# Attention and routed experts in one kernel: slot clearings ahead of the first batch, an own row buffer for the last, paired tails, squares on another engine

## The chip, the cores and the metric

One core of a Trainium2 chip runs the whole program. The metric is the time of one execution on the device in microseconds (us), the median of several executions.

## What is computed

32 images become 36 patch embeddings each; with a class token and 128 text tokens every sequence has S = 165 tokens of width D = 192. Attention with 8 heads, each as wide as the model, and then a mixture of 8 experts (two of them per token, a limit of 1650 tokens for each expert) are added to the stream. Everything is in float32. From the reference, cut:

```python
h = concatenate([patches(x) @ W.T + b with class token, txt]) # 32 x 165 x 192
# attention on layernorm(h)
qkv = x @ W_qkv + b_qkv                        # 192 -> 3 * 8 * 192
attn = softmax(einsum('bhqd,bhkd->bhqk', q, k)) / sqrt(192)
h = h + (attn @ v).reshape(b, n, 8 * 192) @ W_proj + b_proj
# experts on layernorm(h): xf, 5280 tokens
probs = softmax(xf @ gate_w.T)
top_p, top_i = top_k(probs, 2);  w = top_p / sum(top_p)
pos = running number of the token within its expert; keep = pos < 1650
buf[expert, pos] = xf                          # rows that stay free are 0
z = 2 * buf * rsqrt(mean((2 * buf) ** 2) + 1e-6) * norm_w
y = buf + (silu(g) * u) @ w2                   # g, u = split(z @ w13)
h = h + sum over the two choices of w * y[expert, pos]
```

## The kernel before

Every float32 operand is split into a rounded high part and a low rest (names with `_h` and `_l`), so that a product is four or five passes on PE. The two parts of what PE leaves in PSUM are made by two engines: ACT writes the high part, and DVE subtracts it from the bank to get the low part. A head has 192 columns: 128 in a "main" tile and 64 in a "tail".

**Stage 1** (0 to about 90 us) embeds the patches and splits the weights of q, k and v (ACT `third_high`, DVE `third_low`). **Stage 3** (1723 us to the end) computes the experts from `slot_rows`, a table in DRAM with one row for each place of each expert.

**Stage 2** lies between them and runs one sequence per turn. A part "before" makes q, k, v of sequence 0; turn 0 is "first", turns 1 to 30 are "mid", turn 31 is "last". Turn i holds the attention of sequence i, the q, k and v of sequence i+1, and, of sequence i-1, the second layer norm, the choice of experts and the scatter of its rows to `slot_rows`. Each engine has its order written out in a function `turn()` of its own: a loop over s = 2 to 10, in which group s of the eight groups of scores, group s-2 of the transposed probabilities and group s-3 of the product with v are dealt with, and after it the "tail end" of the turn with q (4 chunks of two heads), k (4 chunks) and the last v. What each engine does there, in words:

- PE: `scores`, `probs_turn` (transposes into the one bank `probs_t_bank`, which it may overwrite only when DVE's `probs_t_l`, L1342 and L1343, has emptied it), `pv`, `v_product`, `zt` and `gate` for sequence i-1, `project`, and at the end `counting` and `qk`. After k it does half of `project(1)` and then the first scores of the next turn, which wait for the last low part of k.
- DVE: `maxes` (L1331), `probs_t_l`, `invs`, `o_low`, `v_low`; the choice of experts in small steps, `choose_likelihood`, `choose_most(0)`, `choose_first(0)`, `choose_most(1)`, `choose_first(1)`, `choose_weights`; `ln2_squares` (L1383), `ln1_stat` for sequence i+2, `qk_low`, `route_counts`, `route_slots`.
- ACT: `exps` (L994), `probs_t_h`, `o_high`, `zt_evac`, `v_evac`, `qk_high`. In turn 0 it also issues the eight `clear_slots` (L1016), one in each of s = 2 to 9, and one `clear_out` (L1019): DMAs that write zeros into `slot_rows` and behind the output. The scatters of turn 1 wait for all nine (`slots_cleared`).
- POOL: `normed` (L806, L807: the probabilities times 1/sum), `ln2_scale`, `residual`, `rms_scale`, then the first layer norm of sequence i+2 (`ln1_start`, `ln1_apply`), `rank` and `scatter` (four indirect DMAs, L783) of sequence i-1.
- SP queues the loads and stores (tokens, v through DRAM, doubled halves of q and o).

PE's results of stage 2 but for scores and transposed probabilities go to a ring of GB = 5 PSUM banks. The class `Uses` lists in which order the banks are used; a bank is free again when ACT (`ring_act`) and DVE (`ring_dve`) have counted it. The rows of sequence i-1 to be scattered stand in `z_row`, one buffer; `ln2_apply(i)` writes it and waits until the scatter of the sequence before has read it (`rows_scattered`).

The evacuation of a chunk of q or k is, on each of the two engines, one instruction for the two mains (ACT L962, DVE L1232, 128x165x2) and one for each of the two tails (ACT L963 and L964, DVE L1237, 64x165).

## Time and profile before

| | us |
|---|---|
| median of 3 runs | 2191.11 |
| lowest, highest | 2191.01, 2192.65 |
| the profiled execution, its own time | 2189.47 |
| its span | 2187.70 |
| PE busy in the span | 1977.0 (90%) |
| DVE busy | 1606.8 (73%) |
| POOL busy | 1222.8 (56%) |
| ACT busy | 1188.7 (54%) |

The mean granted clock of TensorE over the span was 0.968 of full speed. Busy shares are means over stages of very different kind: the turns of stage 2 take some 1600 us and are cut in the rows below by the time at which each turn's `maxes` of group 0 begins. "idle before <-X" in a row is the time for which the engine had nothing to run, and what released it.

### The profile page before, as it was taken

The page shows a single profiled execution, that of the slowest core. Times are in us where ns is not written, and L with a number is a line of the kernel's source. Part 1 is how long each engine was busy: PE and PEld are TensorE (multiplying, and loading weights), DVE is VectorE, ACT ScalarE, POOL GpSimd, SP SyncE. Part 2 cuts the span into 40 slices and gives each one's busy share as a digit, 9 for nine tenths or more (in the row PEclk, how much of TensorE's full clock was granted, in tenths as well). Part 3 has the DMA queues.
Part 4 walks back from the last instruction along what each step waited for, and adds up shares of the span by engine and source line. Part 5 has one row for each costly group of instructions (what it writes and reads, how often), then busy time and mean ns, then how long its engine had stood idle before and what let it go on. Part 6 is the DMA issues. An engine that isn't in the chain of part 4 may idle for free.

```text
span 2187.7 us, 59387 instructions
## 1 busy us (share of the span) xinstructions
PE 1977.0 (90%) x17550; PEld 1877.8 (86%) x17550; DVE 1606.8 (73%) x5773; ACT 1188.7 (54%) x3994; POOL 1222.8 (56%) x2823
## 2 busy tenths in 40 slices
PE   3378999999999999999999999999997599999997
PEld 3367898999989899998989999899996499999997
DVE  3444888888888888888888888888876477777774
ACT  2343666566566656656665665666564255555553
POOL 0221666666666666666666666666656245555444
PEclk9686999999999999999999999999999699999999
DMA  9467444544454454444445544544453244444432
GB/s 201 85 193 202 127 124 118 135 123 114 116 135 117 118 136 125 114 115 132 121 118 132 130 112 115 132 122 118 128 132 83 57 76 75 74 74 74 74 48 25
DMA packets 306911, 248.89 MB, mean 114 GB/s; under 512 B 87010, under 2 KB 299585, under 8 KB 306801
## 3 DMA queue, kind: packets, MB, share of 16 engines
q1 hardware_dynamic: 249788, 217.03, 38.6%
q0 software_dynamic: 41984, 19.26, 6.7%
q10 hardware_dynamic: 15093, 12.03, 2.0%
q8 instruction: 23, 0.38, 0.1%
q14 instruction: 23, 0.19, 0.0%
HBM read 121.13 MB, written 108.18 MB: 105 GB/s over the span
## 4 chain that ended last, share of the span: by engine, by line
PE 33%; POOL 30%; issue 23%; DVE 5%; ACT 3%; DMA 3%; POOLq 2%; SPq 0%; ACTq 0%; DVEq 0%
PE bank L1609 29%; POOL slot_rows L783 8%; POOL probs_n L807 4%; POOL probs_n L806 3%; POOL tick L685 2%; PE bank L1774 2%; POOL rs L727 2%; ACT probs L994 2%; DMA bias_raw<-in_L_attn_b_qkv 1%; POOL x_norm L745 1%; PE bank L1907 1%; POOL x_norm L746 1%; POOL rms L753 1%; POOLq L479 1%; POOL out_rows L888 1%
## 5 line engine op out<-in xcount | busy, mean ns | idle before, releaser
L806 POOL TENSOR_TENSOR probs_n<-probs,row_inv 83x128 f32<-83x128 f32 x512 | 207.8, 406 | 245.3 <-DVE row_inv L1336 244.2
L994 ACT ACTIVATE probs<-bank,neg_max 83x165 f32<-83x165 f32 x512 | 197.9, 391 | 192.2 <-DVE neg_max L1331 189.5
L888 POOL DMA_INDIRECT out_rows<-y_out,token_i x128 | 205.6, 1607 | 86.6 <-issue 74.9
L783 POOL DMA_INDIRECT slot_rows<-z_row,slot_i x128 | 220.6, 1724 | 40.3 <-issue 37.3
L1609 PE MATMUL bank<-xt_h,wq_h 128*128 128x166 f32 x768 | 213.3, 278 | 2.0 <-DVE o_l L1352 2.0
L1609 PE MATMUL bank<-xt_l,wq_hb 128*128 128x166 f32 x768 | 213.4, 278 | 0.0
L1609 PE MATMUL bank<-xt_h,wq_l 128*128 128x166 f32 x768 | 213.2, 278 | 0.0
L1609 PE MATMUL bank<-xt_h,wq_hl 128*128 128x166 f32 x768 | 213.1, 278 | 0.0
L1774 PE MATMUL bank<-ident,probs_n 83*128 83x83 f32 x1024 | 142.5, 249 | 77.0 <-DVE pt_h L1343 54.3
L1609 PE MATMUL bank<-xt_l,wq_h 128*128 128x166 f32 x768 | 212.0, 276 | 0.0
L807 POOL TENSOR_TENSOR probs_n<-probs,row_inv 83x126 f32<-83x126 f32 x512 | 211.2, 413 | 0.0
L685 POOL TENSOR_TENSOR tick<-tick 1x1 f32<-1x1 f32 x350 | 75.4, 226 | 238.3 <-DVE y_out L1559 150.5
L1774 PEld LDWEIGHTS bank<-ident,probs_n 83*128 83x128 f32 x1024 | 95.4, 142 | 120.4 <-POOL probs_n L807 49.0
L1000 ACT CAST pt_h<-bank 128x332 fp32r<-128x332 f32 x256 | 112.3, 439 | 150.4 <-PE bank L1774 115.8
L979 ACT ACTIVATE v_out<-bank 96x384 fp32r<-96x384 f32 (+1 forms) x256 | 126.2, 493 | 120.7 <-PE bank L1609 111.4
L1609 PE MATMUL bank<-zst_h,up_w 128*128 128x416 f32 x512 | 185.0, 361 | 2.6 <-DVE zst_l L1535 2.6
L1609 PE MATMUL bank<-zst_l,up_w 128*128 128x416 f32 x512 | 180.4, 352 | 0.0
L1245 DVE SCALAR_TENSOR_TENSOR v_out<-bank,v_out 96x384 fp32r<-96x384 f32 (+1 forms) x256 | 139.7, 546 | 43.8 <-ACT v_out L979 40.6
L1609 PEld LDWEIGHTS bank<-xt_h,wq_h 128*128 128x128 f32 x768 | 148.9, 194 | 2.9 <-DVE o_l L1352 2.1
L1351 DVE TENSOR_TENSOR o_l<-bank,o_h 128x84 fp32r<-128x84 f32 (+7 forms) x480 | 115.8, 241 | 46.2 <-ACT o_h L1011 35.5
L1609 PEld LDWEIGHTS bank<-xt_h,wq_hl 128*128 128x128 f32 x768 | 149.2, 194 | 0.0
L1609 PEld LDWEIGHTS bank<-xt_l,wq_hb 128*128 128x128 f32 x768 | 149.2, 194 | 0.0
(257 smaller groups left out, 8140.8 us busy)
## 6 DMA issues: line engine op xcount, KB each, us to landing
v_rows<-v_out SPq DMA_DIRECT2D x128, 288.0 KB, 2.6
v_rows<-v_out SPq DMA_DIRECT2D x128, 240.0 KB, 3.5
v_h<-v_rows SPq DMA_DIRECT2D x64, 384.0 KB
v_l<-v_rows SPq DMA_DIRECT2D x64, 384.0 KB
v_rest<-v_rows SPq DMA_DIRECT2D x192, 126.0 KB
q_h<-q_h SPq DMA_DIRECT2D x32, 330.0 KB, 3.5
slot_rows<-empty_row ACTq DMA_DIRECT2D x8, 1313.0 KB
zs_in<-slot_rows SPq DMA_DIRECT2D x32, 328.2 KB
```

Source lines behind the costliest of these rows:

```text
L685: wait = carried(pool, 0, lambda to: nc.gpsimd.tensor_tensor(to, tick[0:1, 0:1], tick[0:1, 0:1], ALU.add))
L783: pool.indirect_dma_start(out=slot_rows, out_offset=bass.IndirectOffsetOnAxis(ap=slot_i[0:m, t, k:k + 1], axis=0), in_=z_row[0:m, t, :], i ...
L806: nc.gpsimd.tensor_tensor(probs_n[:, g % 2, t, 0:KEYS], main, inv.to_broadcast([T0, KEYS]), ALU.mult)
L807: nc.gpsimd.tensor_tensor(thrice, rest.unsqueeze(1).to_broadcast([T0, 3, REST]), inv.unsqueeze(2).to_broadcast([T0, 3, REST]), ALU.mult).t ...
L888: pool.indirect_dma_start(out=out, out_offset=bass.IndirectOffsetOnAxis(ap=token_i[:, c, t:t + 1], axis=0), in_=y_out[:, c % 2, t, :], in_ ...
L979: nc.scalar.activation(v_out[0:m, n % V_SLOTS, 0, :], src[0:m, 0:2 * D], ACT.Copy, scale=float(D) ** -0.5).then_inc(ring_act, 1)
L994: nc.scalar.activation(probs[:, g % 3, t, 0:S], src[:, t, 0:S], ACT.Exp, bias=neg_max[:, g, t:t + 1], accum_out=row_sum[:, g, t:t + 1]).th ...
L1000: nc.scalar.copy(pt2_h[:, g % 2, :, 0:SP], src).then_inc(probs_t_high, 1)
L1245: nc.vector.scalar_tensor_tensor(low, src[0:m, 0:2 * D], float(D) ** -0.5, high.bitcast(F32), ALU.mult, ALU.subtract).then_inc(ring_dve, 1)
L1351: nc.vector.tensor_tensor(o_l[:, js, s_], main[:, i_, :], o_h[:, 0, js, s_].bitcast(F32), ALU.subtract)
L1609: last = nc.tensor.matmul(dst, lhs, rhs, start=start and n == 0, stop=stop and n == len(pairs) - 1)
L1774: last = nc.tensor.transpose(probs_t_bank[:, part * SP + t * T0:part * SP + (t + 1) * T0], probs_n[:, g % 2, t, part * KEYS:(part + 1) * K ...
```

## The change

1. **Clearings.** ACT issues five `clear_slots` before the part "before", after it has waited for the tokens of sequences 0 and 1 (`h_loaded`). The other three stand at s = 3, 5 and 7 of turn 0, `clear_out` at s = 9.
2. **The last sequence's rows** get a buffer of their own, `z_last` (`z_of(b)`). `ln2_apply(31)` waits for no scatter; `route_slots(31)` does. POOL computes `ln2_scale(31)` between rank and scatter of sequence 30.
3. **Paired tails.** The columns of the weights and the bias are laid out so (`pieces`) that the tails of two chunks in two neighbouring banks hold heads that belong side by side. `tail_banks` is a view over both banks, and each engine takes the four tails of a pair of chunks with two instructions of 64x165x2 where there were four of 64x165. ACT's tails wait for DVE's main of the chunk before (`main_low`), and the bank of an even chunk is counted free together with that of the odd one. Chunk 6 of v moves from s = 10 to between q and k, on all engines.
4. **Squares** of the second layer norm are made by ACT (`squares`, in s = 5 between `zt_evac` and `v_evac`), two instructions, and no longer by DVE at the end of s = 4.
5. **Order on DVE, PE and POOL.** The experts' choice comes one step earlier (`choose_most(0)` in s = 7, `choose_first(1)` and the weights in s = 9); `ln1_stat(i+2)` moves from s = 8 to after chunk 1 of q; `route_counts` and PE's `counting` come ahead of q; `route_slots` stands after chunk 1 of q. POOL does rank and scatter of sequence i-1 before the layer norm of i+2. `project(1)` puts 28 instead of 26 of its passes ahead of the next turn's scores.
6. Stage 1 has one more small DMA for the bias and a few more instructions in `third_high` and `third_low`, since a piece with tails is now two.

```diff
...
+EARLY_CLEARS = 5
...
-            uses += routing[2:] if follows else []
-            uses += q[1:] + k + v[7:] if leads else []
-            return uses + y[1:]
+                uses += [v[s - 4]] if 4 <= s < 10 and leads else []
+            if not leads:
+                return uses + routing[2:] + y[1:]
+            return uses + (routing[2:] if follows else []) + q + v[6:7] + k + v[7:] + y[1:]
 
         self.lists = {
...
-            return [(both(dst[:, :, 0:256]), src[:, :, :, 0:128]), (both(dst[:, :, 256:]), src[:, :, :, 128:D])]
+            four = lambda t: t.rearrange("p (g b) c -> p g b c", b=2)
+            tails_ = src.rearrange("p n k d -> p (n k) d").rearrange("p (g h b) d -> p g h b d", h=2, b=2)
+            return [(both(dst[:, :, 0:256]), src[:, :, :, 0:128])] + [
+                (four(dst)[:, :, b, 256:].rearrange("p g (h d) -> p g h d", h=2), tails_[:, :, :, b, 128:D]) for b in range(2)]
...
+
+        def z_of(b):
+
+            return z_last if isinstance(b, int) and b == LAST else z_row
...
+
+        def tail_banks(part, kind, n):
+
+            begin = {"before": 0, "first": uses.size("before")}.get(part, uses.size("before") + uses.size("first"))
+            first = (begin + uses.lists[part].index((kind, n - 1))) % GB
+            assert first + 1 < GB
+            return ring_banks[:, first:first + 2, 2 * SP:2 * SP + S].rearrange("p k s -> p s k")
...
+                store_v(part, i, 5)
                 double_o(i, part, 1)
                 double_q(i, part)
-                store_v(part, i, 7)
+                store_v(part, i, 6, 7)
 
             sp.wait_ge(stage1_done, 4)
...
+                if follows:
+                    rank(i - 1)
+                    if part == "last":
+                        ln2_scale(i)
+                    scatter(i - 1)
                 if two_follow:
                     ln1_start(i + 2)
                     step(rs_polish(0), carry=True)
                     for t in range(2):
                         ln1_apply(t)
-                if follows:
-                    rank(i - 1)
-                    scatter(i - 1)
                 return step.n
 
...
                 src = use(part, i, (kind, n))
-                src = src[:, 0:3 * SP].rearrange("p (k s) -> p k s", k=3)
+                src = src[:, 0:2 * SP].rearrange("p (k s) -> p s k", k=2)
                 main, pair = (q_h[:, 0, :], q_h[:, 1, :]) if kind == "q" else (k_h, k_hl)
-                r = pair[:, 0:ROWS].rearrange("p (s j) -> p j s", j=HEADS)
-                pairs = main[:, 0:ROWS].rearrange("p (s j) -> p s j", j=HEADS)
-                nc.scalar.copy(pairs[:, :, 2 * n:2 * n + 2], src[:, 0:2, 0:S].rearrange("p k s -> p s k"))
-                nc.scalar.copy(r[0:64, 2 * n, :], src[0:64, 2, 0:S])
-                nc.scalar.copy(r[0:64, 2 * n + 1, :], src[64:128, 2, 0:S]).then_inc(ring_act, 1)
+                by_token = lambda t: t[:, 0:ROWS].rearrange("p (s j) -> p s j", j=HEADS)
+                last = nc.scalar.copy(by_token(main)[:, :, 2 * n:2 * n + 2], src[:, 0:S, :])
+                if n % 2:
+                    a.wait_ge(main_low, (0 if part == "before" else i * 4 + 4) + 2 * (kind == "k") + n // 2 + 1)
+                    ends = tail_banks(part, kind, n)
+                    for half in range(2):
+                        js = slice(2 * (n - 1) + 2 * half, 2 * (n - 1) + 2 * half + 2)
+                        last = nc.scalar.copy(by_token(pair)[0:64, :, js], ends[64 * half:64 * half + 64])
+                last.then_inc(ring_act, 1)
 
...
+            def squares(b):
+                a.wait_ge(z_ready, b + 1)
+                for t in range(2):
+                    nc.scalar.activation(square[:, t, :], z_of(b)[:, t, 0:D], ACT.Square,
+                                         accum_out=rms[:, 0, t:t + 1]).then_inc(z_squares, 1)
...
                 for s in STEPS:
-                    if part == "first" and s - 2 < E:
-                        clear_slots(s - 2)
-                    if part == "first" and s == HEADS + 2:
+                    if part == "first" and s in (3, 5, 7):
+                        clear_slots(EARLY_CLEARS + (s - 3) // 2)
+                    if part == "first" and s == 9:
                         clear_out()
...
                     if s == 5 and follows:
                         zt_evac(part, i, i - 1)
-                    if s >= 4 and leads:
+                        squares(i - 1)
+                    if 4 <= s < 10 and leads:
                         v_evac(i, part, i + 1, s - 4)
                 if leads:
-                    for kind in "qk":
-                        for n in range(4):
-                            qk_high(i, part, kind, n)
+                    for n in range(4):
+                        qk_high(i, part, "q", n)
+                    v_evac(i, part, i + 1, 6)
+                    for n in range(4):
+                        qk_high(i, part, "k", n)
                     v_evac(i, part, i + 1, 7)
 
             a.wait_ge(pads_ready, 2)
             a.wait_ge(const_ready, 11)
+            a.wait_ge(h_loaded, 32)
+            for e in range(EARLY_CLEARS):
+                clear_slots(e)
             xt_high(0, "before", 0)
             for n in range(4):
...
             def qk_low(i, part, kind, n):
                 src = use(part, i, (kind, n))
-                src = src[:, 0:3 * SP].rearrange("p (k s) -> p k s", k=3)
+                src = src[:, 0:2 * SP].rearrange("p (k s) -> p s k", k=2)
                 hm, lm, pair = (q_h[:, 0, :], q_l, q_h[:, 1, :]) if kind == "q" else (k_h, k_l, k_hl)
-                by_chunk = lambda t: t[:, 0:ROWS].rearrange("p (s j) -> p j s", j=HEADS)
+                by_token = lambda t: t[:, 0:ROWS].rearrange("p (s j) -> p s j", j=HEADS)
                 js = slice(2 * n, 2 * n + 2)
-                by_token = lambda t: t[:, 0:ROWS].rearrange("p (s j) -> p s j", j=HEADS)[:, :, js]
-                nc.vector.tensor_tensor(by_token(lm), src[:, 0:2, 0:S].rearrange("p k s -> p s k"), by_token(hm).bitcast(F32), ALU.subtract)
-                r = by_chunk(pair)
-                for k in range(2):
-                    j = 2 * n + k
-                    dst = by_chunk(q_l1)[0:64, j, :] if kind == "q" else r[64:128, j, :]
-                    last = nc.vector.tensor_tensor(dst, src[64 * k:64 * k + 64, 2, 0:S], r[0:64, j, :].bitcast(F32), ALU.subtract)
-                last.then_inc(ring_dve, 1)
+                last = nc.vector.tensor_tensor(by_token(lm)[:, :, js], src[:, 0:S, :], by_token(hm)[:, :, js].bitcast(F32), ALU.subtract)
+                if n % 2 == 0:
+                    last.then_inc(main_low, 1)
+                else:
+                    ends = tail_banks(part, kind, n)
+                    for half in range(2):
+                        js = slice(2 * (n - 1) + 2 * half, 2 * (n - 1) + 2 * half + 2)
+                        dst = by_token(q_l1)[0:64, :, js] if kind == "q" else by_token(pair)[64:128, :, js]
+                        last = nc.vector.tensor_tensor(dst, ends[64 * half:64 * half + 64], by_token(pair)[0:64, :, js].bitcast(F32), ALU.subtract)
+                    last.then_inc(ring_dve, 2)
 
...
 
             def route_slots(b):
                 v.wait_ge(slots_ranked, b + 1)
+                if z_of(b) is z_last:
+                    v.wait_ge(rows_scattered, 64 * LAST)
...
-                if not earliest:
+                if not earliest and z_of(i) is z_row:
                     v.wait_ge(rows_scattered, i * 64)
                 for t in range(2):
...
                             choose_likelihood(i - 1)
+                            choose_most(0)
                         if s == 8:
-                            choose_most(0)
                             choose_first(0)
+                            choose_most(1)
                         if s == 9:
-                            choose_most(1)
-                        if s == 10:
...
-                    if s >= 4 and leads:
+                    if 4 <= s < 10 and leads:
                         v_low(i, part, s - 4)
-                    if s == 8 and two_follow:
-                        ln1_stat(i + 2)
-                    if s == 4 and follows:
-                        ln2_squares(i - 1)
-                if leads:
-                    qk_low(i, part, "q", 0)
                 if follows:
                     route_counts(part, i, i - 1)
                 if leads:
+                    qk_low(i, part, "q", 0)
                     qk_low(i, part, "q", 1)
-                    qk_low(i, part, "q", 2)
+                if two_follow:
+                    ln1_stat(i + 2)
                 if follows:
                     route_slots(i - 1)
                 if leads:
...
-                    passes(dst[0:m, 0:D], pairs[:26], stop=False)
+                    passes(dst[0:m, 0:D], pairs[:28], stop=False)
                     between()
...
                         gate(part, i, i - 1)
                     if s == 9:
                         project(i, part, 0)
-                    if s >= 4 and leads:
+                    if 4 <= s < 10 and leads:
                         v_product(i, part, s - 4)
-                if leads:
-                    qk(i, part, "q", 0)
                 if follows:
                     counting(part, i, i - 1)
                 if not leads:
                     project(i, part, 1)
                     return
-                for n in range(1, 4):
+                for n in range(4):
...
```

DVE in a mid turn, s = 8, before. L1286 to L1288 are `choose_likelihood`, L1351 and L1352 `o_low`, L1245 `v_low`, L1342 and L1343 `probs_t_l` of group 6, L1293 to L1296 `choose_most(0)`:

```order
L1286 TENSOR_REDUCE r<-rt 83x2
L1287 RECIPROCAL r<-r 83x2
L1288 TENSOR_TENSOR rt<-rt,r 83x16
L1351 TENSOR_TENSOR o_l<-bank,o_h 128x4x21
L1352 TENSOR_TENSOR o_l<-bank,o_h 64x4x21
L1351 TENSOR_TENSOR o_l<-bank,o_h 128x4x21
L1352 TENSOR_TENSOR o_l<-bank,o_h 64x4x21
L1245 SCALAR_TENSOR_TENSOR v_out<-bank,v_out 96x384
L1342 TENSOR_TENSOR pt_l<-bank,pt_h 128x166
L1343 SCALAR_TENSOR_TENSOR pt_h<-pt_h,low_rows,bank 128x166
L1293 TENSOR_REDUCE r<-rt 83x2
L1294 TENSOR_TENSOR rt<-rt,r 83x16
L1296 TENSOR_TENSOR rt<-rt,expert_no 83x16
```

The same place now. `choose_most(0)` (L1335 to L1338) has `o_low`, `v_low` and `probs_t_l` (L1386, L1387) behind it:

```order
L1328 TENSOR_REDUCE r<-rt 83x2
L1329 RECIPROCAL r<-r 83x2
L1330 TENSOR_TENSOR rt<-rt,r 83x16
L1335 TENSOR_REDUCE r<-rt 83x2
L1336 TENSOR_TENSOR rt<-rt,r 83x16
L1338 TENSOR_TENSOR rt<-rt,expert_no 83x16
L1395 TENSOR_TENSOR o_l<-ring_banks,o_h 128x4x21
L1396 TENSOR_TENSOR o_l<-ring_banks,o_h 64x4x21
L1395 TENSOR_TENSOR o_l<-ring_banks,o_h 128x4x21
L1396 TENSOR_TENSOR o_l<-ring_banks,o_h 64x4x21
L1287 SCALAR_TENSOR_TENSOR v_out<-ring_banks,v_out 96x384
L1386 TENSOR_TENSOR pt_l<-bank,pt_h 128x166
L1387 SCALAR_TENSOR_TENSOR pt_h<-pt_h,low_rows,bank 128x166
```

So DVE comes to `probs_t_l` of group 6 three instructions later than before, and no longer after them.

POOL at the end of a mid turn, before: L745 and L746 are `ln1_apply`, L763 to L773 `rank`, L783 `scatter`:

```order
L745 TENSOR_SCALAR x_norm<-h_in,neg_mean,rs 83x192
L746 TENSOR_SCALAR x_norm<-h_in,neg_mean,rs 83x64
L763 TENSOR_TENSOR rt<-counts,base 83x16
L764 TENSOR_TENSOR base<-base,counts 83x8
...
L772 TENSOR_TENSOR rt<-rt,dump_row 83x16
L773 TENSOR_TENSOR slot_of<-rt 83x2x8
L783 DMA slot_rows<-z_row,slot_i 13644x202 x4
L864 UNCONDITIONAL_BRANCH
L864 ISA
L802 ISA
L806 TENSOR_TENSOR probs_n<-probs,row_inv 83x128
```

Now rank (to L793) and scatter (L803) stand first, the layer norm (L760 to L766) last, ahead of the loop's branch and `normed(0)` (L826):

```order
L793 TENSOR_TENSOR slot_of<-rt 83x2x8
L803 DMA slot_rows<-z_row,slot_i 13644x202 x4
L760 TENSOR_SCALAR neg_mean<-mean_var 83x2
L746 TENSOR_SCALAR rs<-mean_var 83x2
L747 TENSOR_TENSOR rs<-rs,minus_half 83x2
...
L765 TENSOR_SCALAR x_norm<-h_in,neg_mean,rs 83x192
L766 TENSOR_SCALAR x_norm<-h_in,neg_mean,rs 83x64
L765 TENSOR_SCALAR x_norm<-h_in,neg_mean,rs 83x192
L766 TENSOR_SCALAR x_norm<-h_in,neg_mean,rs 83x64
L886 UNCONDITIONAL_BRANCH
L886 ISA
L822 ISA
L826 TENSOR_TENSOR probs_n<-probs,row_inv 83x128
```

The eleven instructions of the layer norm have changed places with rank and scatter.

ACT ahead of the part "before" issues the five clearings (L1047) now, where nothing stood between the constant and `xt_high` (L993):

```order
L969 COPY minus_half<-minus_half 1x1
L1047 DMA slot_rows<-empty_row 104x16x202 x5
L993 CAST xt_h<-ring_banks 128x2x165
L1004 ACTIVATE v_out<-ring_banks 96x384 x4
L982 CAST q_h<-ring_banks 128x165x2 x2
L988 CAST q_h<-ring_banks 64x165x2 x2
L982 CAST q_h<-ring_banks 128x165x2 x2
L988 CAST q_h<-ring_banks 64x165x2 x2
```

`q_h` shows the new form of the evacuations: two mains (128x165x2), then two tails for both (64x165x2).

## Rows read from the trace of the kernel before

**Rows 1.** Windows of turn 0 and a mid turn; columns as the first row names them.
```profile
core 0: us, PE busy (x) PEld busy (x) DVE busy (x) ACT busy (x) POOL busy (x), PEclk, DMA share, GB/s
134.79:215.02 80.23, 58.53 (x399) 55.06 (x400) 31.98 (x111) 27.52 (x103) 16.34 (x44) 0.72 0.80 221
...
815.02:862.95 47.93, 46.07 (x439) 43.62 (x438) 39.16 (x154) 28.96 (x106) 31.34 (x82) 1.00 0.48 123
```

**Rows 2.** Timeline, PE, mid turn: start us, us, engine, line, op, tile, count.
```profile
841.95 0.36 PE L1774 MATMUL bank<-ident,probs_n 83*128 83x83 f32 x2 [0.29 <-POOL probs_n L807]
...
861.21 0.36 PE L1774 MATMUL bank<-ident,probs_n 83*128 83x83 f32 x2 [0.62 <-DVE pt_h L1343]
```

**Rows 3.** The clearings as a tile (ns min/median/max), and ACT's and DVE's timeline.
```profile
L1016 ACTq DMA_DIRECT2D slot_rows<-empty_row x8: 632/6558/8557, 136.8 to 177.9; - x8
...
105.95 0.44 ACT L968 CAST xt_h<-bank 128x330 fp32r<-128x330 f32 x1 [19.60 <-PE bank L1714]
...
99.08 0.07 DVE L1452 MEMSET rt<- 83x16 f32 x1 [7.87 <-POOL z_row L847]
```

**Rows 4.** Window within turn 0 in which a clearing alone is under way.
```profile
148.00:150.00 2.00, 0.00 (x0) 0.00 (x0) 0.00 (x0) 0.03 (x1) 0.00 (x0) 1.00 0.92 303
```

**Rows 5.** Timeline, ACT's queue, the first two clearings.
```profile
136.81 0.63 ACTq L1016 DMA_DIRECT2D slot_rows<-empty_row  x1
...
138.90 1.41 ACTq L1016 DMA_DIRECT2D slot_rows<-empty_row  x1
```

**Rows 6.** Timelines of DVE and POOL behind the last turn.
```profile
1686.56 0.24 DVE L1255 BATCH_NORM_AGGREGATE mean_var<-stats 83x2 f32<-83x6 f32 x2
...
1693.52 0.23 POOL L726 TENSOR_SCALAR rs<-mean_var 83x2 f32<-83x2 f32 x1
...
1696.68 0.67 DVE L1259 TENSOR_SCALAR z_row<-h_mid,mean_var,rs 83x192 f32<-83x192 f32 x2 [9.88 <-DMA slot_rows<-z_row,slot_i]
```

**Rows 7.** Timeline, DVE, the same mid turn.
```profile
849.72 0.34 DVE L1383 CUSTOM_DVE_ANT_0 square<-z_row 83x192 f32<-83x192 f32 x1
...
850.46 0.49 DVE L1331 TENSOR_REDUCE neg_max<-bank 83x2 f32<-83x330 f32 x1
...
853.14 0.55 DVE L1245 SCALAR_TENSOR_TENSOR v_out<-bank,v_out 96x384 fp32r<-96x384 f32 x1
...
860.71 0.37 DVE L1343 SCALAR_TENSOR_TENSOR pt_h<-pt_h,low_rows,bank 128x166 fp32r<-128x166 f32 x1
861.00 0.16 DVE L1293 TENSOR_REDUCE r<-rt 83x2 f32<-83x16 f32 x1
...
861.61 0.17 DVE L1301 TENSOR_REDUCE r<-rt 83x2 f32<-83x16 f32 x1
...
868.16 0.18 DVE L1302 TENSOR_TENSOR rt<-expert_of_real,r 83x16 f32<-83x16 f32 x1
868.38 0.42 DVE L1309 TENSOR_TENSOR r<-r 83x2 f32<-83x2 f32 x1
```

**Rows 8.** ACT's ACTIVATE of 192 columns in stage 3: ns min/median/max.
```profile
L1099 ACT ACTIVATE zs_in<-zs_in x128: 437/441/469, 1744.5 to 2166.3; 104x192 f32<-104x192 f32 x128
```

**Rows 9.** Timeline, POOL, mid turns.
```profile
830.41 2.11 POOL L783 DMA_INDIRECT slot_rows<-z_row,slot_i  x1 [0.53 <-issue]
...
836.82 1.40 POOL L783 DMA_INDIRECT slot_rows<-z_row,slot_i  x1 [0.30 <-issue]
840.42 0.40 POOL L806 TENSOR_TENSOR probs_n<-probs,row_inv 83x128 f32<-83x128 f32 x1 [2.20 <-DVE row_inv L1336]
...
864.41 0.18 POOL L685 TENSOR_TENSOR tick<-tick 1x1 f32<-1x1 f32 x1 [1.75 <-DVE mean_var L1255]
...
868.78 0.41 POOL L746 TENSOR_SCALAR x_norm<-h_in,neg_mean,rs 83x64 f32<-83x64 f32 x1
873.38 0.21 POOL L763 TENSOR_TENSOR rt<-counts,base 83x16 f32<-83x16 f32 x1 [4.20 <-DVE r L1320]
```

**Rows 10.** DVE's evacuations of q and k, tails and mains: ns min/median/max.
```profile
L1237 DVE TENSOR_TENSOR k_hl<-bank,k_hl x256: 451/482/515, 124.1 to 1651.6; 64x165 fp32r<-64x165 f32 x128
...
L1232 DVE TENSOR_TENSOR k_l<-bank,k_h x128: 501/509/541, 123.5 to 1650.6; 128x330 fp32r<-128x330 f32 x128
```

81 lines of the change are left out of this document (41 added, 40 removed).

## The prediction

> **What bounds the kernel now.** I read the busy time by windows first. A mid turn [rows 1] takes 47.93 us, of which PE is busy 46.07 at the full clock (1.00, the 2.4 GHz level); DVE has 39.16, POOL 31.34, ACT 28.96. So the turns are PE's, and the only things that lengthen one are the waits ahead of PE. Then PE's timeline in that turn [rows 2]: I found four waits over 0.25 us, 1.8 us together; the two shown are those that the change reaches. One is for POOL's normalised probabilities at the start of the turn (0.29), the other for DVE's `pt_h` in s = 9 (0.62): PE may not transpose group 7 before DVE has emptied the bank of group 6. Work taken from DVE, ACT or POOL elsewhere in the turn gives PE nothing; work put ahead of these two gives a longer turn at once.
>
> Turn 0 is another matter: 80.23 us with PE busy for 58.53 at a granted clock of 0.72 of full, DMA engines 0.80 busy [rows 1]. Its ACT issues the nine clearings, and they don't return at once: their spread is 0.63 to 8.56 us, median 6.56 [rows 3]. The first two are taken in 0.63 and 1.41 us [rows 5], then the queue is full, and each further one holds ACT until an older one has drained. After the last turn, POOL, DVE and PE are idle in turn over a serial chain [rows 6]. Everything is set against the profiled execution's 2189.47 us; the median of the runs is 2191.11, 1.6 above, and I add the sum to the median.
>
> **Stage 1.** One more small DMA and some five smaller splits on the ACT and DVE chain: +1.0, between 0 and 2.5 (five times 0.5, the length of an instruction of that size in rows 10).
>
> **Five clearings ahead of "before".** ACT turns x into its high part at 105.95, for which it had been idle since long before (19.60); it was free for the clearings from 99.1, when DVE had its last pads (row at 99.08) [rows 3]. Two go at 0.63 and 1.41. Each of the other three waits for one to drain. A clearing is 1313 KB; at the 303 GB/s of the window 148:150, where nothing else ran [rows 4], it takes 4.44 us, and the median of those beside other traffic was 6.56 [rows 3]. ACT is then free at 114.5 or at 120.8. I take 116, near the lower end, since as yet nothing but this moves: **+10** (ends +8.5 and +15), all of it on the path, for nothing of the part "before" gets by without ACT's `xt_h`. The Trainium skill (DMA: Bandwidth & Descriptors, Specifications) states about 358 GB/s for the HBM of one core. By that a clearing would take an estimated 3.8 us and the term would be about 8; the 303 GB/s of the window stays below it, and decides.
>
> **Turn 0.** Without blocks it is a mid turn without the work for a sequence before it. A mid turn is 47.93; the three clearings and `clear_out` that are left stand two steps apart, some 7 us, and 4.44 to 6.56 drain one. I take 48.5: **-31.7**. Ends: 45.3 (a mid turn without 2.6 of zt, gate and counting) and 56 (one block of 7.4, the last clearing). The clock then doesn't fall either, as PE doesn't rest: it fell after ACT's blocks had left PE idle [rows 1].
>
> **Last sequence.** Its statistics were ready at 1686.8, `ln2_scale` began at 1693.52 behind the scatter of sequence 30, `ln2_apply` at 1696.68 after an idle 9.88 [rows 6]. Now rank is followed by `ln2_scale` at once: it starts when the scatter used to start, 1685.9 or when the statistics are there, so 6.7 to 7.6 earlier; and the wait for the scatter (8 us) falls under the routing chain, which is longer. **-7.5**, ends -5 and -9; +0.6 in that turn for the same moves as below.
>
> **Mid turns, DVE.** `choose_most(0)` ran from 861.00 to 861.61, behind `pt_h` of group 6; now it stands ahead of it [rows 7]. DVE came to that `pt_h` without idle time and PE was waiting for it [rows 2], so +0.61. It could be hidden only if DVE reached s = 8 earlier.
>
> Squares: on DVE they ran from 849.72 until `maxes` of group 5 at 850.46, 0.74 us [rows 7], and ACT's exponentials of group 5 waited for that. On ACT the nearest row is an ACTIVATE of 192 columns between SBUF buffers, 441 ns [rows 8]; two of them, pitched a little under that, each with a read of its accumulator, I put at 0.93. They come ahead of ACT's `v_evac(1)`, whose low part DVE took at 853.14 without idle time, right ahead of `maxes` of group 6 [rows 7]. Pulled forward by 0.74 and pushed back by 0.93, that is +0.19; the ends are -0.74 (only the gain arrives) and +0.93 (only the loss). Together **+0.80** a turn. The Trainium skill (SBUF — State Buffer, Who interferes with whom) says that a DVE instruction with two SBUF inputs and a GpSimd one that reads SBUF block each other. `choose_most(0)` has two such and now lies where POOL normalises group 7; L1309, of two columns, took 0.42 beside POOL's `x_norm` where its neighbours took 0.17 to 0.18 [rows 7], which agrees. By that the step would cost up to 0.5 a turn more, some 15 us over all.
>
> **Mid turns, POOL.** Before: the scatter ended at 838.22 (836.82 + 1.40), and POOL then idled 2.20 us before `normed(0)` at 840.42 [rows 9]. The layer norm lay at 864.41 to 869.19, long ahead of need. In the turn before, rank began at 825.45 (873.38 - 47.93) and the scatter's first DMA at 830.41 [rows 9]: 3.8 us of rank, 1.2 for DVE's slots. Now the counts come ahead of q, and rank starts at 869.5 (a chunk of q and of counting sooner than 873.38). The slots are there at 875.4 (DVE has two chunks of q and `ln1_stat` between), the scatter of 7.8 us (830.41 to 838.22) runs 876.2 to 884.0, and the layer norm's 4.8 us behind it end at 888.8. `normed(0)` was due at 888.35 (840.42 + 47.93). So **+0.5** a turn on PE's wait at the turn's start; ends 0 and +1.5 (DVE's slots one chunk of q late, or the loop's branch, now straight ahead of `normed(0)`, with the 0.5 to 2.2 us by which the gap bounds it). Turn 1 has no such scatter ahead of it. Growth: 0.80 for turn 1, 1.30 for 29 turns: **+38.5**.
>
> **Paired tails.** A tail of 64x165 takes 482 ns where a main of 128x330 takes 509 [rows 10]. So the length hardly follows the elements, and 64x330 should take about 0.5: four tails become two, 1 us less per pair on both engines, 4 us a turn. All of it is beside PE's 1.66 us per chunk of q and k, which DVE and ACT kept up with before: 0. The even bank comes free one chunk later, and with five banks this costs nothing, as two chunks are still ahead. v6 moved, 28 passes for 26, the counts: order alone, the same PE work: 0. If this cover fails, the last low part of k is late and the next turn's first scores wait.
>
> **Sum:** 1.0 + 10 - 31.7 - 7.5 + 38.5 + 0.6 = **+10.9**; 2191.1 + 10.9 = **2202.0**. The gains come once (-27.6 net), the growth 30 times. They balance at 0.92 a turn; 0.2% (4.4 us, about what a measurement of this kernel can tell from no change) is 0.15 a turn either way, so below 0.77 it is faster and above 1.07 slower.
>
> **Rivals.**
> 1. *The moves are hidden and the kernel is faster.* DVE's load in the steps falls by 0.74 and by v6's evacuation; if that carries through the loop of `maxes`, exponentials and `row_inv`, DVE is early in s = 8 by as much as `choose_most(0)` costs, and POOL is done by 888.35. For it: PE has no wait between 849.8 and 861.2 in my reading, so DVE may gain there. Against: ACT's squares lie in the same loop. Growth 0 gives 2191.1 - 27.6 = 2163.5; with 0.2 a turn 2169.5. Deciding point: growth under 0.77.
> 2. *Paired tails cost by the element.* Then two tails of 330 columns cost 0.96 each, nothing is saved, and the work of a pair comes at its end: k3's low part is 1 to 1.7 us later each turn. 31 x 1.7 = 53, so 2255. Against it: [rows 10].
> 3. *The clearings cost more than they free.* ACT is held to 120.8 and the rest blocks turn 0 once or twice more (56 to 60): the one-time gain is some 16 and not 27.6, which with the growth gives 2213.
> 4. *Only a part of the growth comes,* one of the two at 0.5 to 0.8: from 2191.1 - 27.6 + 24 = 2187.5 (0.8 a turn) on: about the same as before.
>
> **Chances.** The forecast (growth over 1.07, one-time terms as worked out) 0.42; rival 1 0.33; rival 2 0.06; rival 3 0.07; rival 4 0.12. Faster is rival 1 alone: 0.33. Same: rival 4, 0.12, and 0.02 of the forecast's edge: 0.14. Slower: 0.53. Cases of both signs hold most of the chance; the likeliest's own range is 2195 to 2218. The whole range runs from 2168 (rival 1 with 0.15 a turn) to 2220 (rival 3 with its ends); out of it are rival 2 and the far ends of rival 1.
>
> **What would show it.** In the profile after: turn 0 near 48.5 us with a clock near 1.00; ACT's `xt_h` of sequence 0 near 116; a mid turn of 49.2; PE's wait for `pt_h` in s = 9 at 1.2 to 1.4 and that for `probs_n` at the turn's start near 0.8; tails of 64x165x2 near 0.5 us; two squares on ACT of 0.93; from the last `maxes` to the end of the scatter of sequence 31 7.5 us less. The prediction is wrong if a mid turn is under 48.7 us, or if turn 0 is over 56.

## The result, and the profile after

| | before | changed |
|---|---|---|
| median, us | 2191.06 | 2223.99 |
| lowest to highest, 4 runs | 2190.99 to 2192.65 | 2214.41 to 2229.93 |
| the profiled execution's span, us | 2187.70 | 2227.50 |

The changed kernel takes 1.0144 of the time before, with a 95% interval of 1.0101 to 1.0188: 33 us slower. Its four runs span 15 us, those of the kernel before 1.7; but 19 later runs of the kernel before lie between 2182.58 and 2197.97, so it scatters as much. The profiled execution is the slowest of the four, 2229.93.

I cut both traces at the first `maxes` of every turn. The last column runs from the start of turn 31 to the end of the span. The row of growth holds the differences, and the row under it what the prediction had for them:

| | start of turn 0 | turn 0 | turns 1 to 30 | mid turn | turn 31 to the end |
|---|---|---|---|---|---|
| before | 134.79 | 80.23 | 1438.3 | 47.94 | 534.4 |
| changed | 158.18 | 66.86 | 1475.1 | 49.20 | 527.3 |
| growth | +23.4 | -13.4 | +36.9 | +1.26 | -7.1 |
| forecast | +11.0 | -31.7 | +38.5 | +1.30 | -6.9 |

The windows of turn 0 and of a mid turn, with columns as in [rows 1] (whose own mid row, 815 to 863, starts in the middle of a turn; it is one period long, and a turn cut at its `maxes`, 790.50 to 838.42, has the same sums within 0.1 us):

```profile
158.18:225.04 66.86, 46.20 (x401) 44.03 (x402) 29.45 (x102) 26.10 (x95) 16.17 (x44) 0.85 0.62 164
913.68:962.89 49.21, 46.35 (x440) 43.72 (x439) 35.06 (x140) 27.02 (x102) 30.76 (x83) 1.00 0.47 121
```

DVE has 35.06 us of work in a mid turn and had 39.16, and PE has the same 46.3: 4 us of relief, and a turn that is 1.26 longer. So it is waits again. PE's timeline in that turn, the rows that answer to [rows 2] and one that has no counterpart before:

```profile
917.02 0.29 PE L1806 MATMUL bank<-ident,probs_n 83*128 83x83 f32 x1 [0.28 <-POOL probs_n L827]
...
936.90 0.29 PE L1806 MATMUL bank<-ident,probs_n 83*128 83x83 f32 x1 [1.26 <-DVE pt_h L1387]
...
955.05 0.34 PE L1641 MATMUL ring_banks<-xt_h,wq_h 128*128 128x166 f32 x1 [0.43 <-DVE q_l L1279]
```

The wait for `pt_h` in s = 9 went from 0.62 to 1.26. The third row is chunk 2 of k, which stands waiting for a bank. Its 0.43 is 0.6 in PE's own sequence: the chunk was due at 954.46 by the 1.66 us of a chunk and began at 955.05. 0.64 and 0.6 make 1.24, all but 0.02 of the growth. The wait for POOL at the start of the turn is what it was.

ACT's timeline ahead of turn 0, to be read beside [rows 3] and [rows 5]:

```profile
87.01 0.19 ACT L969 COPY minus_half<-minus_half 1x1 f32<-1x1 f32 x1 [0.64 <-DMA h_rows<-emb]
99.90 23.85 ACTq L1047 DMA_DIRECT2D slot_rows<-empty_row  x5
123.79 0.44 ACT L993 CAST xt_h<-ring_banks 128x330 fp32r<-128x330 f32 x1 [36.59 <-issue]
...
135.71 0.49 ACT L1004 ACTIVATE v_out<-ring_banks 96x384 fp32r<-96x384 f32 x1 [6.18 <-DMA v_rows<-v_out]
```

The five clearings held ACT for 23.85 us, and then v's stores came 6.18 us late behind their bytes. The rate at which they drain stands in the window 110:122, in which no engine computes, and more strictly in 116:124, in which the DMA queues' table has ACT's queue q10 alone:

```profile
110.00:122.00 12.00, 0.00 (x0) 0.00 (x0) 0.00 (x0) 0.00 (x0) 0.00 (x0) 0.50 0.83 234
...
DMA packets 2374, 1.90 MB, mean 238 GB/s; under 512 B 17, under 2 KB 2374, under 8 KB 2374
...
q10 hardware_dynamic: 2374, 1.90, 83.9%
```

In the first, 0.12 MB of the 2.81 are of SP's queue. 234 to 238 GB/s with the DMA engines 0.83 busy make 5.7 us for a clearing of 1313 KB. Over the whole hold, 99.9 to 123.8, q10 moved 4.97 MB: 208 GB/s, 6.5 us for a clearing. And in turn 0, PE's and POOL's longest waits:

```profile
179.50 0.99 POOL L809 TENSOR_TENSOR h_res<-h_res,proj_bias 83x384 f32<-83x384 f32 x1 [11.38 <-DMA h_res<-h_rows]
...
181.35 0.51 PE L1806 MATMUL bank<-ident,probs_n 83*128 83x83 f32 x2 [8.41 <-POOL probs_n L827]
...
201.63 0.45 PE L1641 MATMUL ring_banks<-wp_hl,o_h 128*83 128x192 f32 x1 [10.12 <-DMA o_h<-o_h]
```

Those two waits of PE, 18.5 us, are as much as the difference between 66.9 and the 48.5 that I forecast. ACT is hardly held in this turn (0.32, 0.32, 1.18 and 0.32 us for its four DMAs). What comes late are the small transfers of SP's queue that are under way beside the clearings. Two of them from issue to landing, first in this turn, then in turn 1 of the kernel before (215 to 263), which has no clearing beside them:

```profile
o_h<-o_h SPq DMA_DIRECT2D x1, 166.0 KB, 14.6
...
h_res<-h_rows SPq DMA_DIRECT2D x2, 72.0 KB, 9.2
```

```profile
o_h<-o_h SPq DMA_DIRECT2D x1, 166.0 KB, 4.4
...
h_res<-h_rows SPq DMA_DIRECT2D x2, 72.0 KB, 2.7
```

The clock is not near 1.00 either. It was 1.00 until the first of the two waits, 0.50 in the 3.7 us behind it (181.3 to 185) and 0.50 again in the 3.4 us behind the second (201.6 to 205), then 0.97.

### The profile page after: what moved, and what is told of

Same layout as the page of the kernel before. It is cut to its first block, busy times and chain, and to the rows that moved or that the text cites. A ratio compares the mean times of both kernels' runs of the same rounds, so it can differ in the third digit from the quotient of the medians.

```text
span 2227.5 us, 59003 instructions
## 1 busy us (share of the span) xinstructions
PE 1977.6 (89%) x17550; PEld 1874.9 (84%) x17550; DVE 1476.9 (66%) x5393; ACT 1127.4 (51%) x3872; POOL 1206.4 (54%) x2823
## 4 chain that ended last, share of the span: by engine, by line
PE 50%; DVE 19%; ACT 10%; issue 10%; POOL 5%; DMA 3%; ACTq 1%; SPq 0%; DVEq 0%; POOLq 0%
PE ring_banks L1641 38%; PE bank L1641 8%; ACT probs L1025 3%; DVE q_l L1279 3%; ACT q_h L988 3%; DVE neg_max L1375 2%; PE bank L1806 2%; POOL slot_rows L803 2%; DVE o_l L1396 2%; DVE v_out L1287 1%; DVE stats L1293 1%; ACT v_out L1004 1%; DMA bias_raw<-in_L_attn_b_qkv 1%; ACTq L1047 1%; DVE pt_h L1387 1%
## 5 line engine op out<-in xcount | busy, mean ns | idle before, releaser
L826 POOL TENSOR_TENSOR probs_n<-probs,row_inv 83x128 f32<-83x128 f32 x512 | 202.7, 396 | 155.3 <-DVE row_inv L1380 154.5
L803 POOL DMA_INDIRECT slot_rows<-z_row,slot_i x124 | 213.1, 1718 | 42.1 <-issue 36.6
L1641 PE MATMUL ring_banks<-xt_h,wq_h 128*128 128x166 f32 x768 | 216.1, 281 | 14.9 <-DVE q_l L1279 14.8
L1641 PE MATMUL ring_banks<-xt_l,wq_hb 128*128 128x166 f32 x768 | 213.2, 278 | 0.0
L1641 PE MATMUL ring_banks<-xt_h,wq_hl 128*128 128x166 f32 x768 | 212.9, 277 | 0.0
L1641 PE MATMUL ring_banks<-xt_h,wq_l 128*128 128x166 f32 x768 | 212.5, 277 | 0.0
L1641 PE MATMUL ring_banks<-xt_l,wq_h 128*128 128x166 f32 x768 | 211.0, 275 | 0.0
L1641 PE MATMUL ring_banks<-zst_h,up_w 128*128 128x416 f32 x512 | 184.7, 361 | 2.6 <-DVE zst_l L1567 2.6
L1641 PE MATMUL ring_banks<-zst_l,up_w 128*128 128x416 f32 x512 | 180.0, 352 | 0.0
L1641 PEld LDWEIGHTS ring_banks<-xt_h,wq_h 128*128 128x128 f32 x768 | 148.6, 194 | 20.9 <-DVE q_l L1279 20.0
L1271 DVE TENSOR_TENSOR q_l<-ring_banks,q_h 128x330 fp32r<-128x330 f32 x128 | 64.8, 506 | 143.9 <-ACT q_h L988 113.4
L1641 PEld LDWEIGHTS ring_banks<-xt_h,wq_hl 128*128 128x128 f32 x768 | 148.9, 194 | 0.0
L1641 PEld LDWEIGHTS ring_banks<-xt_l,wq_hb 128*128 128x128 f32 x768 | 148.9, 194 | 0.0
```

Source lines behind the costliest of these rows:

```text
L803: pool.indirect_dma_start(out=slot_rows, out_offset=bass.IndirectOffsetOnAxis(ap=slot_i[0:m, t, k:k + 1], axis=0), in_=z_of(b)[0:m, t, :], ...
L826: nc.gpsimd.tensor_tensor(probs_n[:, g % 2, t, 0:KEYS], main, inv.to_broadcast([T0, KEYS]), ALU.mult)
L1641: last = nc.tensor.matmul(dst, lhs, rhs, start=start and n == 0, stop=stop and n == len(pairs) - 1)
```

## The experiments

Twelve kernels ran; "now" is the changed kernel, "before" the one before. Starts and turns are from the profiled execution of each, times are medians.

| label | start | turn 0 | mid turn | time | of before, 95% |
|---|---|---|---|---|---|
| e1_most_back | 158.2 | 66.6 | 48.52 | 2206.0 | 1.0062 (1.0041, 1.0083) |
| e2_slots_behind_q2 | 159.8 | 54.1 | 50.40 | 2247.3 | 1.0273 (1.0247, 1.0299) |
| e3_clears_in_turn0 | 132.3 | 84.7 | 49.22 | 2224.4 | 1.0160 (1.0143, 1.0177) |
| e4_squares_dve | 155.2 | 56.7 | 49.27 | 2221.4 | 1.0150 (1.0112, 1.0189) |
| e5_slots_early | 154.5 | 65.0 | 47.83 | 2186.4 | 0.9983 (0.9959, 1.0007) |
| e6_slots_early_spread | 138.1 | 58.3 | 47.89 | 2166.1 | 0.9887 (0.9856, 0.9917) |
| e7_before_spread | 134.5 | 58.6 | 47.94 | 2169.9 | 0.9904 (0.9877, 0.9931) |
| e8_before_z_last | 135.3 | 83.6 | 47.94 | 2185.6 | 0.9973 (0.9956, 0.9991) |
| e9_before_spread_z_last | 136.3 | 59.1 | 47.91 | 2165.3 | 0.9885 (0.9868, 0.9903) |
| e10_no_h_wait | 152.3 | 64.8 | 49.20 | 2216.7 | 1.0116 (1.0098, 1.0134) |
| e11_spread_into_turn1 | 138.2 | 58.3 | 47.91 | 2169.7 | 0.9898 (0.9877, 0.9919) |
| e12_residual_late | 136.5 | 56.0 | 47.94 | 2170.5 | 0.9900 (0.9876, 0.9923) |

**e1: `choose_most(0)` back.** On the changed kernel:

```diff
                             choose_likelihood(i - 1)
-                            choose_most(0)
                         if s == 8:
+                            choose_most(0)
                             choose_first(0)
```

> The changed kernel with choose_most(0) put back behind probs_t_l of group 6. Theory A (the step stands between DVE and the bank that PE waits for): PE's wait in s = 9 goes from 1.26 back to about 0.62, the mid turn from 49.20 to 48.57 us, the whole 30 turns and so 19 us less than the changed kernel. Rival B (DVE's chain of the steps is late anyway, for the squares on ACT or for choose_most(1) that now stands in s = 8): the wait stays over 1.0 and the mid turn over 49.0.

The mid turn fell by 0.68 to 48.52, the time by 18 us; PE's waits for `pt_h` are at the old sum (32.1 us over turns 1 to 30, 33.5 before, 52.7 in the changed kernel). Theory A. That it is 0.68 and not the 0.61 of [rows 7] has a part in these rows of the changed kernel, DVE and POOL:

```profile
934.29 0.17 DVE L1335 TENSOR_REDUCE r<-rt 83x2 f32<-83x16 f32 x1
934.49 0.17 DVE L1336 TENSOR_TENSOR rt<-rt,r 83x16 f32<-83x16 f32 x1
934.69 0.26 DVE L1338 TENSOR_TENSOR rt<-rt,expert_no 83x16 f32<-83x16 f32 x1
...
934.52 0.40 POOL L827 TENSOR_TENSOR probs_n<-probs,row_inv 83x126 f32<-83x126 f32 x1
```

One of the two steps with two SBUF inputs took 0.26 for 0.17 beside POOL's last normalisation, as it did in most turns (its median there is 0.26; that of the same step in `choose_most(1)` is 0.17). The Trainium skill (SBUF — State Buffer, Who interferes with whom) says that a DVE instruction with two SBUF inputs and a GpSimd one that reads SBUF contend, and this row agrees; here that is 0.09 a turn, not the 0.5 that I allowed for it.

**e2: slots and statistics one chunk later.** On the changed kernel, DVE:

```diff
                     qk_low(i, part, "q", 1)
+                    qk_low(i, part, "q", 2)
                 if two_follow:
                     ln1_stat(i + 2)
                 if follows:
                     route_slots(i - 1)
                 if leads:
-                    qk_low(i, part, "q", 2)
                     qk_low(i, part, "q", 3)
```

> The changed kernel with ln1_stat and route_slots on DVE one chunk of q later, behind chunk 2. Theory A: the 1.3 us of these two hold up DVE's main of chunk 2, ACT's paired tails wait for that main, and the bank of q chunk 2 comes free 0.6 us too late for k chunk 2; now the wait of PE for q_l (0.43 in the row, 0.6 in PE's own sequence) is gone, mid turn 48.6, 18 us less in all. Rival B (the paired evacuation by itself is too slow: tails of 0.62 and the ping-pong between the engines): the wait stays at 0.3 or more. Rival C: slots 0.5 us later make the scatter and the layer norm behind it late for normed(0), and the mid turn wins less than 0.2.

PE's wait for `q_l` is gone, as A has it, and the turn got longer by 1.2 all the same: rival C, and something more that none of the three had. POOL's and PE's rows at a turn's start (915.06), and behind them the row of the changed kernel that answers to the second:

```profile
917.61 0.38 POOL L766 TENSOR_SCALAR x_norm<-h_in,neg_mean,rs 83x64 f32<-83x64 f32 x1
917.96 0.39 POOL L826 TENSOR_TENSOR probs_n<-probs,row_inv 83x128 f32<-83x128 f32 x1
...
918.05 0.36 PE L1746 MATMUL ring_banks<-ident,x_norm 83*128 83x83 f32 x2 [0.36 <-POOL x_norm L766]
...
915.51 0.40 POOL L826 TENSOR_TENSOR probs_n<-probs,row_inv 83x128 f32<-83x128 f32 x1 [0.23 <-DVE row_inv L1380]
```

POOL's layer norm now reaches into the next turn; `normed(0)` and PE's transposes of x wait for it (13.0 us over turns 1 to 30 for the transposes alone). One chunk of q ahead of the slots on DVE, and POOL was late. In the changed kernel POOL idled 0.23 us ahead of `normed(0)`: its new order cost nothing there by that slack only.

That is not yet 1.2. The turns of this run are of two kinds, as two of its windows show, and a stretch of the first of them:

```profile
915.06:965.46 50.40, 47.29 (x440) 45.00 (x439) 35.31 (x141) 27.20 (x102) 30.80 (x83) 0.97 0.45 116
1414.83:1464.22 49.39, 46.23 (x440) 43.61 (x439) 35.15 (x140) 27.08 (x102) 30.62 (x81) 1.00 0.46 119
...
922.00:925.00 3.00, 3.00 (x22) 3.00 (x22) 1.92 (x7) 1.43 (x8) 2.45 (x10) 0.50 0.94 204
```

At a clock of 1.00 a turn took 49.4, 0.2 over the changed kernel: what POOL's lateness costs is about what the bank gave back, as C says. In 16 of turns 2 to 30 the granted clock was 0.97 or less, and they took 50.4 and more, with PE busy for 1 us more; in the one shown it stood at 0.50 (the 1.2 GHz level) from 922 to 925, right behind four waits of PE, 1.4 us together (0.28 and 0.46 stand there in the changed kernel, whose clock is 1.00 in each of these turns). But the turns of 49.4 have the same four waits and kept 1.00; why the clock fell in the others, no row here shows. So of the 1.2 us, 0.2 are of rival C and 1.0 of the clock.

**e3: all clearings in turn 0.** The five ahead of "before" taken out, turn 0 as it was:

```diff
-            a.wait_ge(h_loaded, 32)
-            for e in range(EARLY_CLEARS):
-                clear_slots(e)
...
+                    if part == "first" and s - 2 < E:
+                        clear_slots(s - 2)
+                    if part == "first" and s == HEADS + 2:
+                        clear_out()
```

> The changed kernel with all nine clearings back in turn 0 as before. Theory A (a clearing costs ACT its full time at the rate at which DMA drains it, wherever it stands): turn 0 starts at 136 instead of 158.2 (18 from the five clearings, 4 to 5 from the v stores behind them) and takes 80 instead of 66.9, so 9 to 10 us less than the changed kernel. Rival B (the early clearings do save, as forecast): turn 0's return costs more than the start gives, the kernel 10 to 20 us slower than the changed one. The mid turn stays 49.2 in either.

Start 132.3, turn 0 84.7: together 217.0 for the changed kernel's 225.0, theory A by the profiles. The medians don't show it (2224.4 and 2224.0), as with the early clearings turn 0 ended anywhere between 211.9 (e4) and 225.0, though e1, e2, e4 and e5 leave its work and its clearings as they are (e2 and e5 place one layer norm's statistics differently in it). What is settled is that these five early clearings gained nothing; whether they cost 0 or 8 us depends on the execution.

The traces show what goes with it: whether `clear_out` meets the first copy of `o_h`. SP's copy and ACT's `clear_out`, in the changed kernel and in e4:

```profile
187.03 2.60 SPq L615 DMA_DIRECT2D o_h<-o_h  x1
187.66 0.32 ACTq L1050 DMA_DIRECT2D out_rows<-empty_row  x1
```

```profile
185.19 0.65 SPq L615 DMA_DIRECT2D o_h<-o_h  x1
186.94 0.32 ACTq L1044 DMA_DIRECT2D out_rows<-empty_row  x1
```

In the changed kernel, e1, e5 and e10, `clear_out` was issued while the copy was still being issued: the copy landed after 13.7 to 14.6 us, and turn 0 took 65 to 67. In e2 and e4 the copy's issue was over first: it landed after 3.1 and 3.3 us, and turn 0 took 54 and 57. About a microsecond of order between two queues goes with 10 us of time; no run moves `clear_out` alone to show it as the cause.

**e4: squares back on DVE,** in the form and place of the kernel before. ACT and DVE:

```diff
                         zt_evac(part, i, i - 1)
-                        squares(i - 1)
...
                         v_low(i, part, s - 4)
+                    if s == 4 and follows:
+                        ln2_squares(i - 1)
```

> The changed kernel with the squares of the second layer norm back on DVE, at the end of s = 4. Theory A (ACT's two squares hold its queue for 0.70 us, DVE's held its own for 0.74, in the same loop): mid turn 49.20 +- 0.06, no difference to be measured. Rival B (the 0.93 us of my forecast): the mid turn falls by 0.19 to 49.0, 6 us in all. Rival C (DVE's relief is worth it): the mid turn gets longer by up to 0.7.

Mid turn 49.27 for 49.20: theory A. The changed kernel's rows on ACT show why:

```profile
926.90 0.39 ACT L1014 ACTIVATE square<-z_row 83x192 f32<-83x192 f32 x1
...
927.26 0.37 ACT L1014 ACTIVATE square<-z_row 83x192 f32<-83x192 f32 x1
...
927.60 0.50 ACT L1004 ACTIVATE v_out<-ring_banks 96x384 fp32r<-96x384 f32 x1
```

From the first square to the next instruction's start it is 0.70 us. My 0.93 came from durations (two of 441 ns and a read), and these instructions overlap, as the rows show: to the end of the last read, at 927.72, it is 0.82. DVE's 0.74 was from start to start.

**e5: slots early, statistics in the shadow of ACT's tails.** On e1, DVE:

```diff
                     qk_low(i, part, "q", 0)
-                    qk_low(i, part, "q", 1)
-                if two_follow:
-                    ln1_stat(i + 2)
                 if follows:
                     route_slots(i - 1)
                 if leads:
+                    qk_low(i, part, "q", 1)
                     qk_low(i, part, "q", 2)
+                if two_follow:
+                    ln1_stat(i + 2)
+                if leads:
                     qk_low(i, part, "q", 3)
```

> The changed kernel with choose_most(0) back, and on DVE route_slots right behind chunk 0 of q (POOL's rank has ended by then) and ln1_stat behind the main of chunk 2, while ACT makes its tails. Theory A (two orders on DVE make the whole growth of a turn): neither PE's wait for q_l nor the late x_norm of the run before; mid turn 47.9 to 48.0, as in the kernel before, 38 us less than the changed kernel in the 30 turns. Rival B (paired tails hold the bank of an even chunk too long in themselves): 0.3 to 0.6 a turn stay, mid turn 48.3 or more.

The mid turn is 47.83, shorter than before the change by 0.11; with a few longer ones among them turns 1 to 30 sum to 1437.7 for 1438.3, so as long as before: theory A. First the changed kernel's DVE from the tails of chunks 0 and 1 on, with ACT's two tails for chunks 2 and 3:

```profile
950.31 0.60 DVE L1293 BATCH_NORM_STATS2 stats<-h_in 83x6 f32<-83x192 f32 x2
...
951.35 0.17 DVE L1370 CAST slot_i<-slot_f 83x4 int32<-83x4 f32 x1
951.54 0.50 DVE L1271 TENSOR_TENSOR q_l<-ring_banks,q_h 128x330 fp32r<-128x330 f32 x1
...
952.08 1.24 ACT L988 CAST q_h<-ring_banks 64x330 fp32r<-64x330 f32 x2 [1.11 <-DVE q_l L1271]
...
953.35 0.52 DVE L1271 TENSOR_TENSOR q_l<-ring_banks,q_h 128x330 fp32r<-128x330 f32 x1 [1.31 <-ACT q_h L988]
```

Statistics and slots hold chunk 2's main to 951.54. ACT, which had waited 1.11 for it (`main_low`), makes its tails; DVE waits 1.31 for these ahead of chunk 3; its own tails end at 955, and chunk 2's bank is free only then. That is a chain over two engines and three waits, which the unpaired code didn't have. The same in e5:

```profile
925.67 0.17 DVE L1370 CAST slot_i<-slot_f 83x4 int32<-83x4 f32 x1
...
927.46 0.51 DVE L1271 TENSOR_TENSOR q_l<-ring_banks,q_h 128x330 fp32r<-128x330 f32 x1
927.88 0.60 DVE L1293 BATCH_NORM_STATS2 stats<-h_in 83x6 f32<-83x192 f32 x2
...
929.29 0.52 DVE L1271 TENSOR_TENSOR q_l<-ring_banks,q_h 128x330 fp32r<-128x330 f32 x1 [0.47 <-ACT q_h L988]
```

Chunk 2's main comes first, and the statistics run while DVE would wait for ACT: 0.47 is left. POOL gets its slots earlier in its turn too, and its layer norm ends ahead of `normed(0)`, which had 1.79 us of idle time before it. Paired tails and POOL's order cost nothing in this arrangement.

**e6 and e7: clearings spread.** On e5 and on the kernel before: three at the point where ACT has ended stage 1, one behind q of "before", three in turn 0 at s = 3, 6, 9, one behind q and `clear_out` behind k of turn 0. ACT (e6), and POOL:

```diff
+            for e in range(3):
+                clear_slots(e)
             a.wait_ge(pads_ready, 2)
...
                 qk_high(0, "before", "q", n)
+            clear_slots(3)
...
+                    if part == "first" and s in (3, 6, 9):
+                        clear_slots(4 + (s - 3) // 3)
...
             def scatter(b):
+                if isinstance(b, int) and b == 0:
+                    pool.wait_ge(slots_cleared, 16 * (E + 1))
                 wait(slots_ready, b + 1)
...
-            pool.wait_ge(slots_cleared, 16 * (E + 1))
```

> The kernel of e5_slots_early, and the clearings spread: three as soon as ACT has ended stage 1 (87 us, nothing to do until 106), one behind q of the part before, three in turn 0 at s = 3, 6, 9, one behind its q and clear_out behind its k; POOL's wait for them stands ahead of the first scatter and not of turn 1. Theory A (a clearing needs 5.7 us of DMA; where ACT has nothing to do and the next is over 8 us off, it costs nothing): turn 0 starts at 136 and takes 52 to 58; 2188 - 25 = 2160 to 2168 in all. Rival B (the DMA engines are the bound of the first 150 us, whatever the places): start and turn 0 together end at 205 or later, as in the run with the clearings in turn 0.

> The kernel before with the same spread of the clearings and nothing else of the change. Theory A: start of turn 0 at 134 to 136, turn 0 at 52 to 58 and not 80; 2191 - 24 = 2167. Rival B: the end of turn 0 stays at 205 to 215 and the kernel gains under 10 us.

Start at 138.1 and 134.5, turn 0 at 58.3 and 58.6, 2166.1 and 2169.9. Theory A by the times and the starts but for 2 us in e6's start; turn 0 lies 0.3 and 0.6 over the 58 that it named. The 20.7 us that I had forecast for the change's own arrangement of the clearings come with this one (2186.4 to 2166.1, and 2191.0 to 2169.9).

**e8: the buffer for the last sequence alone,** on the kernel before: `z_of`, its uses and the waits as in the change, of which the core is

```diff
                     rank(i - 1)
+                    if part == "last":
+                        ln2_scale(i)
                     scatter(i - 1)
...
-                if not earliest:
+                if not earliest and z_of(i) is z_row:
                     v.wait_ge(rows_scattered, i * 64)
```

> The kernel before with the buffer of its own for the last sequence alone. Theory A (the term of my sum, which the changed kernel shows as 6.4 us from the start of turn 31 to the last scatter): 7 us less, 2184. Rival B (the part of it is given back, as the scatter of sequence 30 waits for ln2_scale): 3 us or less.

0.9973 (0.9956, 0.9991), 5 us by the medians: between what the two name. In the traces the last scatter DMA of the program stands 56.5 us behind the start of turn 31, where it stood 63.8 behind: 7.3 us, and all of it reaches stage 3 in the profiled execution (527.1 for 534.4 from there to the end).

**e9: both,** e7 and e8 together.

> The kernel before with the spread clearings and the buffer of its own for the last sequence, nothing else. Both gains lie in stretches that don't touch: 21 from the first run, 5 to 7 from the second, 2191 - 27 = 2164 (2161 to 2166), faster than both kernels. Rival: the two overlap somewhere I do not see, and it stays at 2168 or more.

2165.3, 0.9885 (0.9868, 0.9903): faster than both kernels, one microsecond over the forecast. e6, which has the rest of the change besides (paired tails, squares on ACT, POOL's order, in the orders of e5), is at 2166.1: 4 us less work a turn on DVE bought nothing to be measured. Its ACT queue, and PE's longest wait in turn 0 (both of e9):

```profile
89.18 11.81 ACTq L1023 DMA_DIRECT2D slot_rows<-empty_row  x3
105.36 0.44 ACT L975 CAST xt_h<-bank 128x330 fp32r<-128x330 f32 x1 [19.87 <-PE bank L1729]
...
159.87 0.37 PE L1789 MATMUL bank<-ident,probs_n 83*128 83x83 f32 x1 [8.84 <-POOL probs_n L814]
```

Three clearings hold ACT for 11.81 us and end at 101, before it is wanted at 105.36, as early as before the change.

**e10: five early clearings without the wait for the tokens.** On the changed kernel:

```diff
+            for e in range(EARLY_CLEARS):
+                clear_slots(e)
             a.wait_ge(pads_ready, 2)
             a.wait_ge(const_ready, 11)
-            a.wait_ge(h_loaded, 32)
-            for e in range(EARLY_CLEARS):
-                clear_slots(e)
```

> The changed kernel with the five early clearings issued at once when ACT has ended stage 1 (87 us), ahead of its waits for the pads and the tokens. Theory A (the five hold ACT for as long as DMA needs to drain all but the last one or two, some 24 us, from wherever they start): ACT free at 111, its xt_h at 111 and not 123.8, start of turn 0 at 143 to 146, 10 to 13 less than the changed kernel's best runs show. Rival B (what the clearings hold up is the load of the tokens, which then come late): xt_h at 118 or later, gain under 6.

```profile
92.32 24.07 ACTq L1047 DMA_DIRECT2D slot_rows<-empty_row  x5
116.51 0.44 ACT L993 CAST xt_h<-ring_banks 128x330 fp32r<-128x330 f32 x1 [27.88 <-issue]
```

They held ACT for 24.07 us where it had been 23.85: the hold is the draining, from wherever it starts, as A says. They started at 92.3 and not at 87, so `xt_h` came at 116.5, between what A and B named for it. Turn 0 started at 152.3, above the 143 to 146 of A. The median fell by 7 us, but the intervals of the two kernels overlap. By the 24 us of the hold A is right in its mechanism.

**e11 and e12: what is left in turn 0.** In e11, on e9:

```diff
-                    if part == "first" and s in (3, 6, 9):
-                        clear_slots(4 + (s - 3) // 3)
+                    if part == "first" and s in (4, 8):
+                        clear_slots(4 + (s - 4) // 4)
+                    if isinstance(i, int) and i == 1 and s == 3:
+                        clear_slots(7)
+                    if isinstance(i, int) and i == 1 and s == 7:
+                        clear_out()
```

In e12, on e9:

```diff
-                residual(i)
+                if part != "first":
+                    residual(i)
                 normed(5, i)
                 normed(6, i)
                 normed(7, i)
+                if part == "first":
+                    residual(i)
```

> As e9_before_spread_z_last, but fewer clearings in turn 0 (s = 4, 8 and behind q) and the last one and clear_out in turn 1 at s = 3 and 7. Theory A (every clearing among the loads of turn 0 costs by what it holds up, 58 us for a turn of 48): turn 0 at 52 to 55, turn 1 at 49 to 50, 2 to 4 us less than e9. Rival B (the same bytes hold up the same loads one turn later, or the first scatter waits for them): no gain, or up to 5 us worse.

> The kernel of e9_before_spread_z_last, and in turn 0 alone POOL adds the projection bias to the residual behind normed(7) and not between normed(4) and normed(5). In e9 POOL waited 11.8 us there for the load of h_res, which had come behind the clearings' bytes, and PE 8.8 us for POOL. Theory A (that wait is what is left of the clearings in turn 0): turn 0 falls from 59.1 to 50 to 52 us, 2156 to 2158 in all. Rival B (v's loads, queued behind h_res and later than it, are the next thing to come late): turn 0 at 56 or more, under 3 us less in all.

Rival B both times. In e11 turn 0 stayed at 58.3 and turn 1 went to 54.9 (48.8 in e9). In e12 the wait for the residual is gone and the next small transfer waits in its place:

```profile
166.34 0.45 PE L1627 MATMUL bank<-wp_hl,o_h 128*83 128x192 f32 x1 [5.04 <-DMA o_h<-o_h]
```

Neither is faster than e9. In each of e9, e11 and e12 PE's longest wait in turn 0 is for a small transfer that was under way beside a clearing: `h_res` in e9, the first copy of `o_h` in e11 (12.0 us from issue to landing) and in e12 (9.3), which in e9 met none and took 3.1. With three of these DMAs in turn 0 (e11) it took as long as with five (e9), so the sum of their bytes alone doesn't set it; which transfer they meet counts too. That turn 0 would take 48 us without any of them is not shown.

## Why the prediction was wrong, step by step

The sign was right and the time, 2224.0, lies above the range. The sum was +10.9 and 33 came.

- **Stage 1, +1.0.** ACT's last instruction of stage 1 went from 86.16 to 87.01, so 0.85. But the same instruction came anywhere from 84.33 to 88.44 in the other runs with the new stage 1, and from 84.84 to 87.17 in those with the old one. The term is too small to be told from that; its 0.85 is no proof of it.
- **Five clearings, +10.** Here the prediction failed first. The step "at the 303 GB/s of the window 148:150, where nothing else ran" was false. PE and DVE ran nothing there, but the DMA queues did, as this view of the same window of the kernel before shows (packets, MB, share of 16 engines; q10 is ACT's, q1 is SP's):

```profile
DMA packets 794, 0.61 MB, mean 303 GB/s; under 512 B 27, under 2 KB 794, under 8 KB 794
...
q10 hardware_dynamic: 422, 0.34, 51.8%
q1 hardware_dynamic: 372, 0.27, 39.7%
```

  The clearing moved 0.34 MB of the 0.61, 170 GB/s. Alone it has 234 to 238, so 5.7 us each, not 4.44; over the whole hold it was 6.5 each, which is the median of 6.56 that I had taken for the upper end only. And I let two go for 2.04 us together, where they took 3.7. The term was 17.8 (123.79 for 105.95, of which 0.8 is that x came later) against my upper bound of 15. The v stores behind the clearings added about another 5, and I had not looked at who queues behind their bytes. The 358 GB/s for HBM in the Trainium skill (DMA: Bandwidth & Descriptors, Specifications) would have led further off than the window did.
- **Turn 0, -31.7.** The second failure, and the largest: -13.4. I priced a clearing in turn 0 by how long it holds ACT's queue, and ACT was held for 2.1 us in all. But small transfers under way beside its bytes land late (9.2 for 2.7 us, 14.6 for 4.4), and PE waited 8.4 and 10.1 us for two of those. Without the second wait, as in e2 and e4, turn 0 takes 54 and 57, about my upper end of 56; the 66.9 has the bad luck of one meeting in it, but no trace with the early clearings comes near the 48.5. That the clock wouldn't fall "as PE doesn't rest" failed with it: PE did rest, and the clock was 0.85 over the turn, low behind each of the two waits. Together the two one-time terms in the profile are +10.0 for -20.7. The miss of 30.7, less 1.8 in the other terms, is the 28.9 us between the forecast of 10.9 and the 39.8 by which the span grew; the median run is some 7 us kinder than the profiled one.
- **Last sequence, -7.5 and +0.6.** -7.1 from turn 31 on, for -6.9. Right in this profile, and e8 shows it alone: 7.2 us in its profile, 5.3 by the medians, and 5.3 between the profiles of e7 and e9.
- **Mid turns, +1.30.** 1.26, but of other parts than I named. That the sum was met to 0.04 is luck. `choose_most(0)`: 0.64 by PE's wait, 0.68 by e1, for 0.61. Right. Squares: 0 for 0.19, a sum of durations where starts should have been taken (e4). POOL: 0 for 0.5, with 0.23 us of slack where I had it 0.45 late (e2). In their place stands the term that I had put at zero.
- **Paired tails, 0.** 0.6 a turn. "With five banks this costs nothing, as two chunks are still ahead" counted banks and left out the new wait `main_low` and what DVE does ahead of the main that it waits for. Tails of q took 0.61 each in ACT and DVE (1.23 for two), k's 0.48 and 0.50, so my 0.5 was low for q. The length of the tails is no cause by itself: e5 keeps it and has no wait.
- **Rivals.** That clearings cost more than they free was rival 3. It had 0.07 of the chance, and 2213. The hold of ACT to 120.8 came close, but its "blocks turn 0 once or twice more" was meant as ACT's blocks, and what came late was SP's small transfers. Rival 2 had tails late at the end of k; what came late was a bank, in the middle.

## What to carry to other kernels

A bulk transfer has two prices: how long it holds the queue that issues it, and what its bytes do to each small load on the critical path beside it. Price both, and take its rate from a window in which the queues' own table shows it alone, not from one in which the compute engines are idle.

Put such transfers where the issuing engine has nothing to do and the DMA engines are idle too, and as few at a time as drain there: three from 89 us on were free, five from 100 us cost 18.

Where two engines take turns over a pair of buffers, walk each wait backwards to what stands ahead of the awaited instruction in its queue. Here 1.3 us of unrelated work between the two halves of the pair made PE 0.6 late; behind the main of the second pair's first half it cost nothing (e5).

## What the runs showed of the hardware

- Writes of rows of 808 bytes (202 elements of 4 bytes) from SBUF to DRAM went at 238 GB/s over 8 us (116 to 124 in the changed kernel) with nothing else under way, with the 16 DMA engines 0.84 busy. Five of 1313 KB issued one behind the other held the issuing engine for 23.85, in another run for 24.07 us.
- The load of two times 72 KB for the residual, issued at 167 us beside the clearings of the changed kernel, was waited for until 179.5; the second of its two halves took 10.1 us from issue to landing.
- In e2 the granted clock fell from 1.00 to 0.50 for 3 us, in 16 of turns 2 to 30, at the same place of the turn, behind waits of PE of 1.4 us and more; those turns took 50.4 us and over, turns with the same waits and a clock of 1.00 took 49.4.
- A tail evacuation of 64x330 elements took 0.61 us for q on both engines, and 0.48 (ACT) and 0.50 (DVE) for k. The tiles that they write differ (the one is half of `q_h`, the other a tile of its own); no run here shows what makes the difference.
